# A five-pass graph network: the second pass's last rows gathered part by part, its sums' memory written in pass one, and the weight folding placed in the graph norm

### Which function is being tuned?

```python
x = _layernorm(x + _L0_gnn_ref(...))   # message sum by destination, GRU
x = _layernorm(x + _L1_gnn_ref(...))   # 8-head attention, gate, graph norm, FFN
x = _layernorm(x + _L2_gnn_ref(...))   # softmax aggregation by destination
x = _layernorm(x + _L3_gnn_ref(...))   # two graph-attention convolutions
```

```python
out = jax.ops.segment_sum(msg.reshape(-1, H * C), dst, num_segments=n)
x_r = x @ Wskip + bskip
beta = jax.nn.sigmoid(jnp.concatenate([out, x_r, out - x_r], axis=-1) @ Wbeta)
h = x + beta * x_r + (1.0 - beta) * out
mean = h.mean(axis=0)
hc = h - gn_ms * mean
var = (hc * hc).mean(axis=0)
h = hc / jnp.sqrt(var + 1e-05) * gn_w + gn_b
ffn = jax.nn.gelu(h @ W1 + b1, approximate=False) @ W2 + b2
return h + ffn
```

### What does the change do?

Three things change. The gathers after `e1` are early: for each part they wait only for the groups up to its last edge. The region of `sums_d` that `e1` will write is written once during `e0`, one group at a time, by a DMA of 128 x 544 values from `X` on ScalarE's queue; `e1`'s ScalarE and the node work after `e0` wait for these writes. The nine folding steps get a semaphore of their own and are spread over the graph norm. TensorE begins them after the last gate. The gathers after `e0` also wait for an earlier step of the counting.

```diff
-        ("s.half2", 1), ("s.odd", 1), ("e1.edges", 0),
-        ("p.turn", 1), ("p.copy", 1), ("p.copy2", 1), ("p.fold", 1), ("p.out", 1), ("p.out2", 1),
-        ("p.cols", 1), ("p.norm", 1), ("g.comp_out", 1))]
+        ("s.half2", 1), ("s.odd", 1), ("e1.edges", 0))]
...
+FOLD_STEPS = ["p.turn", "p.copy", "p.copy2", "p.fold", "p.out", "p.out2", "p.cols", "p.norm", "g.comp_out"]
...
+        def fold_turn(eng, name):
+
+            if FOLD_STEPS.index(name):
+                eng.wait_ge(fold_done, FOLD_STEPS.index(name))
...
-            early = e in ("e2", "e3", "e4")
+            early = e != "e0"
             if e == "e0":
                 pool.wait_ge(attr_saved, ATTR_SAVED)
-                turn(pool, "s.nrun")
+                turn(pool, "s.blank")
...
-        def fold_vector(dve):
+        def fold_vector(dve, part):
...
+            if part == 0:
+                dve.wait_ge(ranks_saved, 16 * 3)
+                step("p.copy").tensor_copy(clip[:, 0, :], PM).then_inc(fold_done, 1)
+                step("p.copy2").tensor_copy(clip[:, 1, 0:D], turn_of_mlp).then_inc(fold_done, 1)
+            elif part == 1:
+                step("p.out").tensor_copy(w("ffn2"), PM).then_inc(fold_done, 1)
+                step("p.out2").tensor_copy(w("mlp"), turn_of_mlp).then_inc(fold_done, 1)
+            else:
+                step("p.norm").tensor_copy(norm_bias[:, 1:3], cols[:, 3:5]).then_inc(fold_done, 1)
+                step("g.comp_out").tensor_copy(comp[:, :, :], cols[:, 8:8 + 4 * HEADS3].rearrange(
+                    "p (n k) -> p n k", n=2)).then_inc(fold_done, 1)
...
+                if kind == "sum":
+                    n = GE * KINDS["e1"]["out"] // P
+                    act.dma_start(out_d["e1"][bass.ds(g * GE + FIRST_SUM, GE), :].rearrange("(p x) d -> p (x d)", p=P),
+                                  X[:, 0:n]).then_inc(first_sums, 16)
...
             if kind == "attn":
+                act.wait_ge(first_sums, 16 * GROUPS)
...
             edges_tensor(pe, "e1")
-            weights_tensor(pe)
+            pe.wait_ge(SEM["e1", "evac"], 2 * GROUPS)
             for name, b, c, tiles in wave("a.den", "gn.sum"):
...
+            turn(pe, "a.d1", len(PARTS) - 1)
+            weights_tensor(pe, 0)
+            weights_tensor(pe, 1)
...
+                    if b == 0:
+                        pe.wait_ge(fold_done, len(FOLD_STEPS))
...
             dve.wait_ge(degrees_here, 32)
+            dve.wait_ge(first_sums, 16 * GROUPS)
...
             edges_vector(dve, "e1")
-            fold_vector(dve)
...
+            fold_vector(dve, 0)
             step("gn.all").tensor_reduce(col[:, 4:5], part_sum[:, 0, :], AX, ALU.add).then_inc(whole_done, 1)
...
+            fold_vector(dve, 1)
             for name, b, c, tiles in wave("gn.sq", "gn.sqsum"):
...
+            fold_vector(dve, 2)
             step("gn.inv").reciprocal(col[:, 8:9], col[:, 7:8]).then_inc(whole_done, 1)
...
+            act.wait_ge(loaded["weights"], LOADS["weights"])
             edges_scalar(act, "e0")
```

More of the change, by code:

```diff
@@ L321, in gnn @@
         whole_done = sem("whole_done")
+        fold_done = sem("fold_done")
         moved = [sem(f"moved{b}") for b in range(len(PARTS))]
@@ L332, in gnn @@
         blank_rows = sem("blank_rows")
+        first_sums = sem("first_sums")
         TABLES = len(PARTS) * 16
@@ L642, in gates_tensor, with weights_tensor @@
             mm.then_inc(whole_done, 1)
-        def weights_tensor(pe):
+        def weights_tensor(pe, part):
             one_bank, o = PM, PS[:, 6 * BANK + P:7 * BANK]
             turn_of_mlp, cols = o[:, 0:D], o[:, D:3 * D]
[L648 to L664, removed]
@@ new lines, in weights_tensor @@
+            if part == 0:
+                for c in range(4):
+                    pe.transpose(one_bank[:, c * D:(c + 1) * D], w("ffn2", c * D, D), w("ident"))
+                pe.transpose(turn_of_mlp, w("mlp"), w("ident")).then_inc(fold_done, 1)
+            elif part == 1:
+                fold_turn(pe, "p.fold")
+                for c in range(4):
+                    pe.matmul(one_bank[:, c * D:(c + 1) * D], clip[:, 0, c * D:(c + 1) * D], cen[:, :], start=True,
+                              stop=True)
+                pe.matmul(turn_of_mlp, clip[:, 1, 0:D], cen[:, :], start=True, stop=True).then_inc(fold_done, 1)
+                fold_turn(pe, "p.cols")
+                for k, name in enumerate(("fb2", "mlp_b")):
+                    pe.matmul(cols[:, 3 + k:4 + k], cen[:, :], w(name), start=True, stop=True)
+                for n, g in enumerate(("g1T", "g2T")):
+                    mm = pe.matmul(cols[:, 8 + n * 2 * HEADS3:8 + (n + 1) * 2 * HEADS3], w(g), att[:, n, :], start=True,
+                                   stop=True)
+                mm.then_inc(fold_done, 1)
@@ L957, in attention_vector @@
                     whole_done, 1)
-        def fold_vector(dve):
+        def fold_vector(dve, part):
             def step(name):
-                turn(dve, name)
+                fold_turn(dve, name)
                 return nc.vector
```

### Where does the old version spend its time?

One profiled execution on the slowest core, in us unless ns is written; L12 is line 12 of the kernel. 1 busy time (PEld: TensorE's weight loads), 2 busy tenths in 40 slices (PEclk: granted clock), 3 DMA queues, 4 the chain that ended last, 5 costly groups with the idle time before them and its releaser, 6 DMA issues.

```text
span 3307.0 us, 62695 instructions
## 1 busy us (share of the span) xinstructions
PE 2337.2 (71%) x14450; PEld 1830.7 (55%) x14450; DVE 2536.1 (77%) x3251; ACT 1914.8 (58%) x3651; POOL 2337.6 (71%) x2164
## 2 busy tenths in 40 slices
PE   2444436699999995866666765777777667777776
PEld 2333333367777773445555553666666656666664
DVE  5444334579999996268888875999999859999996
ACT  2111112667777772657777765677777537777774
POOL 7777774477777773077777775777777777777773
PEclk7555557999999997867887766899999879999998
DMA  7555553267777771046666653778877557777882
GB/s 257 127 129 129 127 131 94 91 182 208 210 210 211 209 209 47 30 136 190 186 187 189 188 177 115 196 214 214 214 213 216 150 162 211 211 215 211 215 216 66
DMA packets 653455, 570.02 MB, mean 172 GB/s; under 512 B 72096, under 2 KB 597846, under 8 KB 652860
## 3 DMA queue, kind: packets, MB, share of 16 engines
q0 software_dynamic: 88336, 220.66, 25.3%
q1 hardware_dynamic: 298108, 175.62, 20.2%
q10 hardware_dynamic: 266928, 172.84, 16.8%
HBM read 385.82 MB, written 183.22 MB: 172 GB/s over the span
## 4 chain that ended last, share of the span: by engine, by line
DMA 21%; POOL 11%; issue 11%; PE 8%; ACT 6%; DVE 3%; ACTq 1%; SPq 0%; DVEq 0%; POOLq 0%
DMA sums_d<-rows_out 20%; POOL rows_in L563 10%; PE PS L571 2%; ACT clip L1230 1%; DMA rows_in<-e_table,src 1%; ACT rows_out L1259 1%; PE PS L775 1%; PE PS L685 1%; ACTq L1263 1%; PE PS L736 1%; PE PS L1522 1%; ACT one_hot L1208 1%; PE PS L612 1%; DVE den L1127 1%; ACT rows_out L1253 1%
## 5 line engine op out<-in xcount | busy, mean ns | idle before, releaser
L563 POOL DMA_INDIRECT rows_in<-e_table,src x1568 | 1738.7, 1109 | 599.6 <-issue 451.6
L1253 ACT ACTIVATE rows_out<-PS 128x512 f32<-128x512 f32 x490 | 291.1, 594 | 542.2 <-PE PS L775 533.6
L1127 DVE TENSOR_TENSOR_SCAN den<-rw,den,pw 128x512 f32<-128x512 f32 x388 | 497.7, 1283 | 96.9 <-PE PS L775 93.9
L1127 DVE TENSOR_TENSOR_SCAN num<-rw,num,pv 128x512 f32<-128x512 f32 x388 | 491.0, 1265 | 0.0
L1230 ACT ACTIVATE clip<-xd 128x512 f32<-128x512 f32 x784 | 484.4, 618 | 7.3 <-DVE xd L1105 6.0
L563 POOL DMA_INDIRECT rows_in<-in_x,src x392 | 391.2, 998 | 126.9 <-issue 117.9
L735 PE MATMUL PS<-W,rows_in 128*128 128x128 f32 x784 | 229.5, 293 | 260.2 <-ACT one_hot L1208 254.5
L775 PE MATMUL PS<-W,num 128*128 128x128 f32 x1960 | 369.0, 320 | 39.2 <-ACT rows_out L1253 23.4
L1053 DVE TENSOR_TENSOR_SCAN num<-flag_b,num,PS 128x512 f32<-128x512 bf16 x97 | 124.1, 1280 | 279.2 <-PE PS L775 279.2
L775 PEld LDWEIGHTS PS<-W,num 128*128 128x128 f32 x1960 | 271.1, 165 | 96.2 <-issue 85.9
L679 PE MATMUL PS<-W,rows_in 128*128 128x128 f32 x392 | 108.4, 432 | 279.0 <-DMA rows_in<-in_x,src 267.7
(11 more groups left out here) (306 smaller groups left out, 4918.4 us busy)
## 6 DMA issues: line engine op xcount, KB each, us to landing
win<-e_window SPq DMA_DIRECT2D x1176, 64.0 KB
sums_d<-rows_out ACTq DMA_DIRECT2D x196, 268.0 KB
sums_d<-rows_out ACTq DMA_DIRECT2D x98, 512.0 KB, 3.1
flag_b<-flags_d SPq DMA_DIRECT2D x294, 128.0 KB
sums_d<-rows_out ACTq DMA_DIRECT2D x98, 272.0 KB
sums_d<-rows_out ACTq DMA_DIRECT2D x98, 256.0 KB, 2.5
rows_in<-e_table,src POOLq DMA_INDIRECT x1568
S<-in_ea SPq DMA_DIRECT2D x98, 256.0 KB
```

Source lines behind the costliest of these rows:

```text
L563: pool.indirect_dma_start(rows_in[:, x.r, j, 0:k], None, table_d[e], bass.IndirectOffsetOnAxis(ap=src[:, c:c + 1], axis=0)).then_inc(SEM[e ...
L1127: nc.vector.tensor_tensor_scan(out[:, s, :], rw[:, s, :], x, init, ALU.mult, ALU.add).then_inc(SEM[e, n], 1)
L1253: nc.scalar.activation(rows_out[:, s, :, 0:D], bank(b).rearrange("p (c d) -> p c d", d=D), ACT.Copy).then_inc(SEM[e, "evac"], 1)
```

### How fast was the old version?

| quantity | value |
|---|---|
| time, median of three | 3296.48 us (3292.43 to 3296.7) |
| profiled execution | 3308.78 us, span 3307.0 us |
| granted TensorE clock, mean | 0.841 |
| TensorE busy | 2337.2 us (71%) |
| VectorE busy | 2536.1 us (77%) |
| ScalarE busy | 1914.8 us (58%) |
| GpSimd busy | 2337.6 us (71%) |
| DMA | 570.02 MB, mean 172 GB/s |

### What was predicted before the run?

The prediction took GpSimd's late gathers to bound the second pass's end, then VectorE and TensorE. 22 us gained, less 1 and 2 us for folding and 1 us for writes, net 18 us, gave 3278 us, range 3265 to 3297 us.

### What happened to the run time?

The kernel now needs 0.59% less time.

The changed kernel takes 3277.67 us (median of seven runs, 3271.25 to 3286.72) against 3296.64 us (3292.43 to 3304.5) for the kernel before, measured beside it. The ratio is 0.9941 with a 95% interval of 0.9928 to 0.9953, so the change saves 19 us, or 0.6%. The profiled execution took 3274.8 us with a span of 3273.0 us.

A forecast was written before the change was run, and what follows sets the result against it.

The forecast's parts named there:

- both halves: Second pass's end: gathers issued early and folding moved into the graph norm, forecast together as 35 us replacing 57.
- The rival: Drain to mean, from the follow-ups: main gain is the folding leaving the drain, where GpSimd's 35.6 us wait ended; no chance given.
- the last one issued near 1269 us: Second pass's sums: 25 gathers (31 us) start at 1238 us and end behind the drain, off the path.
- 35 us of node work in place of 57 us: Folding's start to graph norm's mean: VectorE and TensorE work with pipeline filling, 35 us, replaces 57 us.
- The filling of the pipeline: Start of the node work after the second pass: about 5 us before the pipeline is full.
- VectorE's own part: Node work after the second pass: about 27 us for six parts and a tile, 30 with waits.
- the 22 us gained: Second pass's end to the mean: 35 us replace 57, before the costs of folding and writes.
- TensorE, named as a second bound: Node work after the second pass: gate matmuls and transposes up to 30 us, less if the clock stays up.
- 1 us ahead of the mean and 2 us behind it: Folding inside the graph norm: two copies, 1 us; perhaps 2 us of VectorE waiting for TensorE before squares are summed.
- The writes in pass one: Pass one: 1 us added, as the extra writes should fit into idle DMA time while GpSimd's issuing sets the pace.
- a dearer case of 80 us: Pass one: added DMA load stretches 392 gathers, 80 us, about 3359 us; chance of slower by over 0.2% 0.12.
- The sum: Whole kernel: 22 us gained at the second pass's end, less folding and write costs, net 18 us.

### Why was the prediction right?

The main cause of the gain is that GpSimd's 25 gathers of the second pass's sums, which had started only behind the drain, left the path; they carry some two thirds of it or more, and the folding that they had waited for carries the rest. The drain is the moment when ScalarE has moved out the last large result of the second pass. Before, GpSimd sat idle for 35.6 us, issued its first gather at 1273.5 us and its last at 1305.8 us, and the graph norm's mean came 58.4 us after the drain. After, the gathers are issued from 1237.7 to 1272.1 us, and the mean comes 37.5 us after the drain. From the drain to the third pass the kernel became 19.1 us shorter, and the medians differ by 19.0 us.

- **Which half carried it.** The prediction summed both halves without parting them. With the early gathers alone (the folding back behind the drain) 13.1 us of the 19.1 us remained, and the kernel took 3281.2 us against 3297.59 us for the kernel before. With the folding's move alone (the gathers waiting for all stores) 5.9 us remained, and it took 3294.16 us, with a ratio to the kernel before of 0.9989 (0.9978 to 1.0001). The rival, that most of the gain came from moving the folding, because GpSimd's wait ended on it, is refuted: with the folding moved and the gathers late, GpSimd still waited 29.7 us and most of the gain was gone.
- **When the gathers end.** The prediction had the last one issued near 1269 us, off the path. It was issued at 1272.1 us, 9.7 us after the drain, as some gathers held GpSimd for up to 1.9 us; that cost nothing, since the chain of work from the drain to the mean holds no gather.
- **What replaced the gathers.** The prediction put 35 us of node work in place of 57 us. Measured, the 37.5 us hold 1 us of folding copies and 36.5 us of node work. The filling of the pipeline was sized too small, 5 us, where the first gated part reached VectorE 7.9 us after the drain: 1.1 us of transposes, a gate of 3.76 us at the low granted clock (0.50, 1.2 GHz), and a table load of ScalarE of 1.28 us stand in it. VectorE's own part was sized right, 27 to 30 us, where 28.0 us went by from there to the last sum. The 57 us were short by as much: they count from the folding's first copy at 1265.5 us, 1.6 us after the drain, and from the drain it was 58.4 us. The two errors cancel in the 22 us gained (58.4 less 36.5 is 21.9), which is luck.
- **TensorE, named as a second bound.** The prediction allowed up to 30 us for TensorE, less if the clock stays up. Measured, TensorE was busy for 23.2 us of the 37.5 us, at a mean granted clock of 0.77. Behind the first gate VectorE was the bound, busy for 25.0 of 28.0 us, with 1.6 us of waits for two gates that took 3.5 us each at granted clocks of 0.56 and 0.54. Half of the gate's products left out took 2.7 us off the stage, 1.7 us of them from the first gate; the rest of that run doesn't test the low clock, because each half gate took 2.05 us at a granted clock of 0.50, as long as a whole one at 1.00 (1.97 us). A stage with whole gates at the low clock throughout wasn't measured.
- **Where the folding went.** The prediction added 1 us ahead of the mean and 2 us behind it. Two of its copies now stand ahead of the mean and take 0.68 and 0.29 us, and from the mean to the first normalized part it is 9.3 us in place of 7.8 us, so 1.5 us: VectorE waits 1.90 us for TensorE's products and then copies for 1 us, while ScalarE already squares.
- **The writes in pass one.** The prediction added 1 us and named a dearer case of 80 us, if the added traffic stretched each gather. With the writes alone in the kernel before, the time was 3295.02 us, a ratio of 0.9997 (0.9983 to 1.0011), which rules out the 80 us but is too coarse to tell 1 us from none. From 100 to 500 us DMA was 0.65 busy in place of 0.54, and a gather held GpSimd for 0.94 us in the median, as before. The Trainium skill, in "DMA: Bandwidth & Descriptors", section "SWDGE vs HWDGE vs iDMA", says that transfers issued by GpSimd and by the other engines feed different queues inside each DMA engine, which serves them in turn. The trace agrees as far as it shows: the gathers landed 0.5 us later in the median (3.9 against 3.4 us), and their issue wasn't held up. The 1.16 us for which a gather of pass two held GpSimd in the mean, from which the dearer case was priced, go with scans of VectorE rather than with load (last section).

The sum came to 18 us, and 19.0 us were measured; the interval of the ratio leaves 15 to 24 us, so that they agree to 1 us says little. The larger difference between the two profiles, 34 us of span, isn't all the change's: 13.3 us of it lie from the third pass on, in work that wasn't changed.

### What carries over to other kernels?

Where a queue of small gathers follows a pass, look at when its first one may start, and at each thing that it waits for: here these were the last store and nine steps of weight folding. Starting the gathers early was worth 13 of the 19 us between drain and third pass, and moving the folding 6. Taking a queue off the path is worth the difference to what then bounds the stage, so size the work that ran in its shadow (here 36.5 us of node work, against 58.4 us with the queue) and not the queue. Steps that pass between two engines with a wait each, such as the folding, fit behind another engine's work: 8.8 us behind the drain became 2.5 us in the norm (1 us ahead of the mean and 1.5 us behind it). When a run is meant to halve an engine's work, read the engine's busy time in it: here the granted clock was lower in that run, and TensorE's busy time hardly changed.

### What did the runs show of the hardware that was not expected?

- The granted clock of TensorE in pass one differs between executions of the same instructions. From 100 to 500 us it was 0.50 in the kernel before, 0.51 in the changed kernel, 0.63 in the run with the folding back behind the drain, and 0.99 and 1.00 in those with late gathers and with half of the gate; the last four have the same pass one. TensorE's busy time in the stretch hardly moved (161.55 us at 0.50, 163.25 us at 0.99). GpSimd issued 314 or 315 gathers at 0.50 and 316 or 318 at the high clock, and the gathers after pass one began at 530.7 and 528.3 us, where the executions at 0.50 had 532.8 to 533.3 us. So the executions at the high clock were 2 to 5 us ahead after pass one; whether the clock made that difference wasn't tried.
- Some gathers hold GpSimd for about twice the usual 0.94 us: in the kernel after, the first of the sums took 1.87 us, and others in the drain took 1.90 and 1.92 us. DMA load by itself isn't it: pass one at a DMA share of 0.65 had none longer than 1.44 us from 100 to 500 us. What the trace shows beside them is a scan of VectorE whose operands all lie in SBUF (`den` and `num`):

```profile
1253.67 1.28 DVE L1136 TENSOR_TENSOR_SCAN den<-rw,den,pw 128x512 f32<-128x512 f32 x1
1253.79 1.92 POOL L552 DMA_INDIRECT R<-sums_d,last_e  x1 [0.30 <-issue]
1254.87 1.26 DVE L1136 TENSOR_TENSOR_SCAN num<-rw,num,pv 128x512 f32<-128x512 f32 x1
```

  From 700 to 1250 us in the kernel after, 90 of 367 gathers held GpSimd for 1.3 us or more, and all 90 overlapped such a scan for 0.68 us or longer; of the 276 that took less than 1.0 us only 46 overlapped one by more than 0.3 us. Pass one scans too, but there an operand comes from PSUM. No run changed the scans, so the cause isn't shown.
